# GpSimd waits for its gathers to land after every fourth one, in a DLRM tower whose grams take two samples a matmul

## The chip, the cores and the metric

The kernel runs on one core of a Trainium2 chip. The metric is the device time of one execution in microseconds; 621.26 us is the median of three runs of the kernel before (620.86 to 625.2). TensorE multiplies, VectorE (DVE) and ScalarE (ACT) work elementwise, GpSimd (POOL) issues the gathers here, and SyncE (SP) issues loads. They run at the same time and wait for each other by semaphores.

## The reference

For each of 2048 samples, 32 embedding rows of 128 floats are looked up, one in each of 32 tables; all 496 dot products between different rows of a sample are taken; 16 dense values are appended; and a network of three layers (512, 256, 1) follows.

```python
e = jnp.stack([tbl_0[ids[:, 0]], ..., tbl_31[ids[:, 31]]], axis=1)   # 2048 x 32 x 128
dot_products = jnp.einsum('bfd,bgd->bfg', e, e)
z = dot_products[:, iu, ju]                                          # pairs f < g
h = jnp.concatenate([z, dense_ctx], axis=1)                          # 2048 x 512
h = jnp.maximum(h @ W_top1 + b_top1, 0.0)                            # 512 x 512
h = jnp.maximum(h @ W_top2 + b_top2, 0.0)                            # 512 x 256
y = h @ W_top3                                                       # 256 x 1
```

## The kernel before, in words

Samples go in tiles of 128, and two tiles make a pair; there are 8 pairs, numbered 0 to 7. Everything is fp32 or fp32 split in two parts.

Of the 32 features, 12 (tables of 1000 rows) are looked up on TensorE: DVE compares the ids with row numbers (`compare`, L602) and makes a one-hot matrix, and TensorE multiplies it with the high and the low part of the table (`select`, L280), 32 matmuls for a unit of two features. These tables are loaded whole at the start, split by ACT (L537) and DVE (L636).

The other 20 features are gathered. GpSimd issues one indirect DMA per tile and feature (L240): 128 rows of 512 B, 64 KB. That is 320 gathers, in 80 chunks of four. A tile has five chunks, a pair ten. Chunk `c` of tile `t` lands in `gathered[:, t, ...]`, and each of its gathers raises the semaphore `chunk_in[t][c]` by 16. The buffer holds one pair: before GpSimd issues a chunk of pair p it waits (L236) until TensorE has transposed the same chunk of pair p - 1, which `chunk_turned` tells. So GpSimd may run one pair ahead. For pair 0 no such wait exists, and it waits for the ids only. In this text chunks are numbered through, 0 to 79, so chunk 10 is the first of pair 1.

TensorE takes a chunk by `turn` (L262): it waits for `chunk_in[t][c]`, transposes four 128x128 blocks into PSUM, and ACT moves them into `rows_T` (L458). When all rows of a tile stand there, the gram follows (`gram_part`, L299): one matmul for each two samples, 64 a tile, which the profile shows as 128 (each fp32 matmul stands in it twice). DVE transposes the grams (L613), and the layers of the network (L333, L341, L324) work on the pair before.

The order on every engine is written out by hand. On TensorE in pair 0: the six units with chunks 0 to 7 between them, chunk 8, the gram of tile 0 (called gram 0 below), chunk 9, a unit of pair 1, the gram of tile 1 (gram 1). In pairs 1 to 6, a loop: units and chunks in turn, layer 1 of the pair before, gram, chunk 7, layer 1, chunk 8, a unit, chunk 9, layer 2, gram, layer 3. In pair 7 chunk 9 (chunk 79 in all) is followed by layer 2, the last gram (`gram_singles`, L308), and all layers of the last pair (L407, L416, L424), with no gather after it.

Of the kernel before, what the change touches and what calls it, by code (L numbers as in the profile page):

```python
# [24 lines left out]
NC = len(CHUNKS)  # L25
PAIR = 2 * P
UNITS = N_SEL // 2
UNIT_SLOTS = 3
RAW_SLOTS = 4

# [32 lines left out]
def dlrm_tower(nc, dense, ids, ids_selected, tables_selected, tables_gathered,  # L63
# [6 lines left out]
    K1, K2, K3 = w1.shape[0] // P, h1_n // P, h2_n // P  # L70
    assert n_pairs >= 3 and (K1, K2, K3) == (4, 4, 2) and NC == 5 and UNITS == 6 and n_pairs >= 4

    with ExitStack() as ctx:
        def sb(name, shape, dt=F32):
            return ctx.enter_context(nc.sbuf_tensor(name, shape, dt))
# [4 lines left out]
        def sem(name):  # L80
            return ctx.enter_context(nc.semaphore(name))
# [7 lines left out]
        onehot = sb("onehot", [P, 2, K_HALF, 2, PAIR], F32R)  # L89
        id_rows = sb("id_rows", [P, UNIT_SLOTS, 2, PAIR], I32)  # L90
        tile_ids = sb("tile_ids", [P, n_tiles, N_GATH], I32)
# [49 lines left out]
        table_in = [sem(f"table_in{f}") for f in range(N_SEL)]  # L141
        id_row_in = [sem(f"id_row_in{s}") for s in range(UNIT_SLOTS)]
        first_ids_in = sem("first_ids_in")
        tile_ids_in = sem("tile_ids_in")
        chunk_in = [[sem(f"chunk_in{b}_{c}") for c in range(NC)] for b in range(2)]
# [23 lines left out]
        def at(i, o, per_pair, more=0):  # L169

            return i * per_pair + (o * per_pair + more)

        def known_first(i, o):
            return isinstance(i, int) and i + o == 0
# [3 lines left out]
        @block.sync  # L178
        def _(sp):
            def load_id_rows(i, o, u):  # L180

                slot = u % UNIT_SLOTS
                if u >= UNIT_SLOTS:
                    sp.wait_ge(onehot_ready, at(i, o, 2 * UNITS, 2 * (u - UNIT_SLOTS + 1)))
                elif not known_first(i, o):
                    sp.wait_ge(onehot_ready, at(i, o - 1, 2 * UNITS, 2 * (u + UNITS - UNIT_SLOTS + 1)))
                rows = ids_selected[2 * u:2 * u + 2, bass.ds(at(i, o, PAIR), PAIR)]
                sp.dma_start(id_rows[:, slot, :, :], rows.unsqueeze(0).broadcast_to([P, 2, PAIR])
                             ).then_inc(id_row_in[slot], 16)

            def load_table(f):

                if f >= RAW_SLOTS:
                    sp.wait_ge(table_ready, f - RAW_SLOTS + 1)
                sp.dma_start(raw(f)[0:SEL_P16, :], tables_selected[f, 0:SEL_P16, :]).then_inc(table_in[f], 16)
                sp.dma_start(raw(f)[SEL_P16:SEL_P, :], tables_selected[f, SEL_P16:SEL_P, :]
                             ).then_inc(table_in[f], 16)

            sp.dma_start(row_no[:, :], row_numbers).then_inc(row_no_in, 16)
            load_id_rows(0, 0, 0)  # L200
            load_table(0)
            load_table(1)
            load_id_rows(0, 0, 1)
            load_table(2)
            sp.dma_start(ident[:, :], identity).then_inc(ident_in, 16)
            load_table(3)
            for u in range(2, UNITS):
                load_id_rows(0, 0, u)
                load_table(2 * u)
                load_table(2 * u + 1)  # L210
            sp.dma_start(mask[:, :, :], upper_mask).then_inc(consts_in, 16)
            for q in range(4):

                sp.dma_start(dense_sb[32 * q:32 * q + 32, :, :],
                             dense.rearrange("(t s q) k -> q s t k", s=P // 4, q=4)[q]).then_inc(consts_in, 16)
            for src, dst in ((w1.rearrange("(k p) n -> p k n", p=P), w1_sb[:, :, :]),
                             (w2.rearrange("(k p) n -> p k n", p=P), w2_sb[:, :, :]),
                             (w3, w3_sb[:, :]), (b1, b1_sb[:, :]), (b2, b2_sb[:, :])):
                sp.dma_start(dst, src).then_inc(weights_in, 16)
            with sp.Fori(0, n_pairs - 1) as i:  # L220
                for u in range(UNITS):
                    load_id_rows(i, 1, u)
            sp.wait_ge(out_stored, n_pairs * 16)

        @block.gpsimd
        def _(pool):
            for p in range(n_pairs):
                for t in range(2):
                    if p == 0 and t == 0:
                        pool.wait_ge(first_ids_in, 16)  # L230
                    elif p == 0:
                        pool.wait_ge(tile_ids_in, 16)
                    for c, (first, n) in enumerate(CHUNKS):
                        if p > 0:

                            pool.wait_ge(chunk_turned, 2 * NC * (p - 1) + NC * t + c + 1)  # L236
                        pool.nop(nofuse=True)
                        for g in range(first, first + n):
                            slot_id = tile_ids[:, 2 * p + t, g:g + 1]
                            nc.gpsimd.indirect_dma_start(  # L240
                                gathered[:, t, g, :], None, tables_gathered[g],
                                bass.IndirectOffsetOnAxis(ap=slot_id, axis=0)).then_inc(chunk_in[t][c], 16)

        @block.tensor
        def _(pe):
            def turn(i, o, cc):
# [4 lines left out]
                if cc == 1 and not known_first(i, o):  # L251

                    pe.wait_ge(sel_moved, at(i, o, UNITS, 1))
                elif cc == 3 and known_first(i, o):
# [462 lines left out]
```

## Time and profile before

| what | value |
|---|---|
| runs of the kernel before | median 621.26 us, 620.86 to 625.2 |
| the profiled execution, its own time | 625.16 us |
| its span, first to last instruction | 623.2 us |
| busy: TensorE matmul, GpSimd, DVE, ACT | 459.8, 325.7, 259.0, 126.5 us |
| mean granted clock of TensorE | 0.863 |

The span counts from the first instruction of the program to the last; 2.0 us of the execution lie outside it. Busy times add up instructions of one engine and overlap those of others. GpSimd's busy time is that of 320 gathers (issuing alone, not the transfer).

### The profile page before, as it was taken

To read this page: it belongs to the slowest core of one execution; us is meant where nothing else is said; L and a number is where in the kernel's file an instruction comes from. 1 tells how busy PE (TensorE), PEld (TensorE's weight loads), DVE (VectorE), ACT (ScalarE), POOL (GpSimd) and SP (SyncE) were. 2 spreads that over 40 slices of the span, in tenths; PEclk is the share of its full clock that TensorE was granted. 3 is DMA by queue.
4 is the path that set the end of the run, shared out by engine and by line. 5 is a ranking of instruction groups with operands and counts; after the bars stand their busy time and mean duration, and the time that the engine had idled before them with its cause. 6 is when DMAs were issued, how large, how long until landed. Compare 5 with 4: busy or idle time off the path is not lost.

```text
span 623.2 us, 11060 instructions
## 1 busy us (share of the span) xinstructions
PE 459.8 (74%) x4564; PEld 410.9 (66%) x4564; DVE 259.0 (42%) x489; ACT 126.5 (20%) x220; POOL 325.7 (52%) x324
## 2 busy tenths in 40 slices
PE   0675311597877796977967796977968878779998
PEld 0675200597766694867857795857858776669977
DVE  2695000186332562436523472425425463328340
ACT  2352000021310221112301221112212212103323
POOL 6887777155654575436646556436656556440000
PEclk9998555597978988878979978779979979689999
DMA  7995322022312232113322233113521234120000
GB/s 160 244 229 167 105 51 55 9 54 75 77 50 52 51 81 71 34 38 71 78 49 58 55 71 79 31 42 56 96 51 38 56 71 88 33 51 18 1 3 1
DMA packets 31292, 42.08 MB, mean 68 GB/s; under 512 B 11076, under 2 KB 24140, under 8 KB 31272
## 3 DMA queue, kind: packets, MB, share of 16 engines
q1 hardware_dynamic: 18936, 20.64, 15.6%
q0 software_dynamic: 10240, 20.99, 14.1%
q10 hardware_dynamic: 2096, 0.17, 0.3%
q8 instruction: 14, 0.23, 0.2%
q14 instruction: 6, 0.05, 0.0%
HBM read 41.77 MB, written 0.01 MB: 67 GB/s over the span
## 4 chain that ended last, share of the span: by engine, by line
PE 53%; issue 18%; another core or an unknown queue 13%; POOL 7%; DVE 4%; DMA 2%; ACT 2%; DVEq 0%; POOLq 0%
PE sel_ps L280 19%; PE gram_ps L299 17%; PE work_ps L333 7%; POOL gathered L240 7%; PE work_ps L262 5%; DVE onehot L602 3%; DMA gathered<-table,tile_ids 2%; PE work_ps L324 2%; ACT rows_T L458 1%; DVE pairs L613 1%; PE work_ps L407 1%; PE work_ps L316 1%; PE work_ps L416 1%; PE work_ps L341 1%
## 5 line engine op out<-in xcount | busy, mean ns | idle before, releaser
L240 POOL DMA_INDIRECT gathered<-table,tile_ids x320 | 325.5, 1017 | 230.6 <-PE work_ps L262 96.0
L280 PE MATMUL sel_ps<-onehot,table_hi 125*128 125x256 f32 x768 | 204.6, 303 | 48.6 <-DVE onehot L602 22.7
L602 DVE TENSOR_SCALAR onehot<-id_rows,row_no 128x512 fp32r<-128x512 int32 x384 | 159.8, 483 | 132.1 <-remote 88.7
L280 PE MATMUL sel_ps<-onehot,table_lo 125*128 125x256 f32 x768 | 199.6, 296 | 0.0
L280 PEld LDWEIGHTS sel_ps<-onehot,table_hi 125*128 125x128 f32 x768 | 158.2, 206 | 51.2 <-issue 34.1
L299 PE MATMUL gram_ps<-rows_T 128*64 128x64 f32 x1920 | 105.0, 258 | 92.9 <-issue 86.0
L299 PEld LDWEIGHTS gram_ps<-rows_T 128*64 128x64 f32 x1920 | 86.7, 167 | 112.8 <-issue 112.5
L280 PEld LDWEIGHTS sel_ps<-onehot,table_lo 125*128 125x128 f32 x768 | 158.2, 206 | 0.0
L613 DVE STREAM_TRANSPOSE pairs<-gram_ps 32x1024 f32<-32x1024 f32 x60 | 74.7, 1246 | 196.2 <-PE gram_ps L299 195.4
L458 ACT ACTIVATE rows_T<-work_ps 128x512 f32<-128x512 f32 x80 | 47.3, 593 | 192.4 <-PE work_ps L262 136.4
L262 PE MATMUL work_ps<-ident,gathered 128*128 128x128 f32 x320 | 54.5, 296 | 14.2 <-DMA gathered<-table,tile_ids 9.8
L467 ACT ACTIVATE rows_T<-sel_ps 128x512 f32<-128x512 f32 x48 | 30.6, 636 | 169.7 <-PE sel_ps L280 85.8
L333 PE MATMUL work_ps<-x,w_sb 128*128 128x256 f32 x224 | 55.4, 392 | 4.3 <-issue 4.2
L262 PEld LDWEIGHTS work_ps<-ident,gathered 128*128 128x128 f32 x320 | 40.1, 151 | 22.4 <-DMA gathered<-table,tile_ids 10.0
L333 PEld LDWEIGHTS work_ps<-x,w_sb 128*128 128x128 f32 x224 | 42.6, 199 | 14.4 <-issue 9.6
L341 PE MATMUL work_ps<-x,w_sb 128*128 128x256 f32 x112 | 25.3, 379 | 0.0
L341 PEld LDWEIGHTS work_ps<-x,w_sb 128*128 128x128 f32 x112 | 20.7, 190 | 2.5
L474 ACT ACTIVATE x<-work_ps 128x512 f32<-128x512 f32 x16 | 17.9, 1116 | 10.8 <-PE work_ps L316 5.5
L482 ACT ACTIVATE x<-work_ps,b_sb 128x256 f32<-128x256 f32 x28 | 11.8, 472 | 27.2 <-PE work_ps L333 27.2
L499 ACT ACTIVATE y_sb<-work_ps 1x256 f32<-1x256 f32 x7 | 2.6, 378 | 58.4 <-PE work_ps L324 58.4
L316 PE MATMUL work_ps<-ident,pairs 128*128 128x128 f32 x64 | 9.7, 274 | 1.4 <-ACT y_sb L499 1.4
L324 PE MATMUL work_ps<-x,w_sb 128*1 128x256 f32 x28 | 10.5, 515 | 0.0
(26 smaller groups left out, 88.1 us busy)
## 6 DMA issues: line engine op xcount, KB each, us to landing
id_rows<-ids_selected SPq DMA_DIRECT2D x48, 256.0 KB
gathered<-table,tile_ids POOLq DMA_INDIRECT x320
pairs<-tables_selected SPq DMA_DIRECT2D x6, 448.0 KB
x<-tables_selected SPq DMA_DIRECT2D x6, 448.0 KB
w_sb<-w SPq DMA_DIRECT2D x1, 1024.0 KB
w_sb<-w SPq DMA_DIRECT2D x1, 512.0 KB
pairs<-tables_selected SPq DMA_DIRECT2D x6, 52.0 KB
x<-tables_selected SPq DMA_DIRECT2D x6, 52.0 KB
```

The source lines that it names most:

```text
L240: nc.gpsimd.indirect_dma_start(gathered[:, t, g, :], None, tables_gathered[g], bass.IndirectOffsetOnAxis(ap=slot_id, axis=0)).then_inc(chu ...
L262: last_op = nc.tensor.transpose(work_ps[:, chunk_bank[cc], g, :], gathered[:, t, first + g, :], ident[:, :])
L280: last_op = nc.tensor.matmul(sel_ps[:, u % 2, e, :], part[0:SEL_P, 2 * u + e, k, :], onehot[0:SEL_P, h, kk, e, :], start=(e == 0 and k == ...
L299: last_op = nc.tensor.matmul(gram_ps[64 * j:64 * j + 64, 64 * s:64 * s + 64], rows, rows, start=True, stop=True)
L324: last_op = nc.tensor.matmul(layer_ps(1, 0)[0:1, :], w3_sb[:, k:k + 1], x2[:, k, :], start=(k == 0), stop=(k == K3 - 1))
L333: last_op = nc.tensor.matmul(layer_ps(0, n), w1_sb[:, k, first:first + P], x0[:, k, :], start=(k == 0), stop=(k == K1 - 1))
L341: last_op = nc.tensor.matmul(layer_ps(0, n), w2_sb[:, k, n * P:(n + 1) * P], x1[:, k, :], start=(k == 0), stop=(k == K2 - 1))
L458: nc.scalar.activation(rows_T[:, t, :, N_SEL + first:N_SEL + first + n], work_ps[:, chunk_bank[cc], 0:n, :].rearrange("p f s -> p s f"), A ...
L467: nc.scalar.activation(rows_T[:, :, :, 2 * u:2 * u + 2].rearrange("p t s e -> p (t s) e"), sel_ps[:, u % 2, :, :].rearrange("p e s -> p s ...
L474: nc.scalar.activation(x0[:, :, t * P:(t + 1) * P].rearrange("p k (s q) -> p k q s", q=4), work_ps[:, bank, :, :].rearrange("p k (q s) -> ...
L602: last_op = nc.vector.tensor_scalar(onehot[:, h, kk, :, :].rearrange("p e s -> p (e s)"), id_rows[:, slot, :, :].rearrange("p e s -> p (e ...
L613: last_op = nc.vector.transpose(pairs[quadrant, t, :, :], doubles()[quadrant, :, q % 2, :].rearrange("p s g -> p g s"))
```

## The change

After the fourth gather of each chunk GpSimd waits until the semaphore of that chunk has its full count, that is, until the four transfers have landed; a `nop` carries the wait. `BURST` is 4, and every chunk has four gathers, so the wait stands at the end of each of the 80 chunks. Nothing else is changed.

```diff
+BURST = 4
 ...
                         for g in range(first, first + n):
                             slot_id = tile_ids[:, 2 * p + t, g:g + 1]
                             nc.gpsimd.indirect_dma_start(
                                 gathered[:, t, g, :], None, tables_gathered[g],
                                 bass.IndirectOffsetOnAxis(ap=slot_id, axis=0)).then_inc(chunk_in[t][c], 16)
+                            if (g + 1) % BURST == 0:
+
+                                pool.wait_ge(chunk_in[t][c], 16 * n * p + 16 * (g + 1 - first))
+                                pool.nop(nofuse=True)
```

GpSimd's instructions of pair 0, first tile, before (`chunk_in0_1` is the semaphore of tile 0, chunk 1; a row with x19 is 19 gathers without a wait):

```order
L240 DMA gathered<-table,tile_ids 128x128 [waits first_ids_in]
L240 DMA gathered<-table,tile_ids 128x128 x19
L240 DMA gathered<-table,tile_ids 128x128 [waits tile_ids_in]
L240 DMA gathered<-table,tile_ids 128x128 x19
L240 DMA gathered<-table,tile_ids 128x128 [waits chunk_turned]
L240 DMA gathered<-table,tile_ids 128x128 x3
```

And the same place after the change:

```order
L241 DMA gathered<-table,tile_ids 128x128 [waits first_ids_in]
L241 DMA gathered<-table,tile_ids 128x128 x3
L241 DMA gathered<-table,tile_ids 128x128 [waits chunk_in0_0]
L241 DMA gathered<-table,tile_ids 128x128 x3
L241 DMA gathered<-table,tile_ids 128x128 [waits chunk_in0_1]
...
L241 DMA gathered<-table,tile_ids 128x128 [waits chunk_in0_4,tile_ids_in]
L241 DMA gathered<-table,tile_ids 128x128 x3
...
L241 DMA gathered<-table,tile_ids 128x128 [waits chunk_in1_4,chunk_turned]
```

No gather has moved; the two runs of 20 gathers are cut into ten of four, and from pair 1 on, where each chunk waited for `chunk_turned` alone, it waits for the landing of the chunk ahead of it too. The other engines' instructions are the same ones in the same order.

## Rows read from the trace of the kernel before

**Rows 1.** The page: busy time of engines, slices of the span, the chain's shares.

```profile
PE   0675311597877796977967796977968878779998
POOL 6887777155654575436646556436656556440000
PEclk9998555597978988878979978779979979689999
DMA  7995322022312232113322233113521234120000
PE 53%; issue 18%; another core or an unknown queue 13%; POOL 7%; DVE 4%; DMA 2%; ACT 2%; DVEq 0%; POOLq 0%
```

**Rows 2.** Who waited for whom in the whole span: total us, times, longest us.

```profile
DVE onehot L602 <- remote: 88.7, 22, 6.3
PE gram_ps L299 <- issue: 86.0, 118, 2.6
POOL gathered L240 <- PE work_ps L262: 96.0, 22, 13.0
```

**Rows 3.** Windows, instructions of L299 alone: us, busy, clock, DMA.

```profile
70.20:121.70 51.50, 11.98 (x128) 9.87 (x128) 0.50 0.17 43
...
166.50:179.50 13.00, 7.68 (x128) 6.07 (x128) 0.80 0.23 62
193.50:202.80 9.30, 6.88 (x128) 5.86 (x128) 0.76 0.24 58
...
590.00:594.00 4.00, 3.95 (x128) 3.81 (x128) 1.00 0.02 4
```

**Rows 4.** Windows of the start: us, busy of PE, PEld, DVE, ACT, POOL, clock, DMA.

```profile
5.00:45.00 40.00, 20.86 (x152) 19.83 (x153) 26.93 (x48) 15.98 (x20) 32.69 (x25) 1.00 1.05 234
45.00:66.50 21.50, 10.04 (x71) 9.59 (x69) 9.84 (x21) 3.69 (x6) 16.93 (x16) 0.81 0.61 162
...
73.00:114.00 41.00, 4.56 (x18) 3.06 (x17) 0.00 (x0) 0.00 (x0) 28.36 (x30) 0.50 0.20 50
114.00:117.60 3.60, 1.05 (x4) 0.91 (x5) 0.00 (x0) 0.00 (x0) 0.00 (x0) 0.50 0.00 0
117.60:121.70 4.10, 4.04 (x71) 3.92 (x71) 0.00 (x0) 0.00 (x0) 0.00 (x0) 0.50 0.02 4
```

**Rows 5.** The chain of waits at the start and end: start us, us, what.

```profile
0.75 1.95 DMA tile_ids<-ids
...
54.13 13.11 DMA gathered<-table,tile_ids
67.28 1.11 PE work_ps L262 x4
...
599.55 0.63 PE work_ps L262 x4
...
621.42 0.27 ACT y_sb L576
```

**Rows 6.** Timeline of GpSimd: start us, busy us, idle before and its releaser.

```profile
3.60 1.08 POOL L240 DMA_INDIRECT gathered<-table,tile_ids  x1 [3.14 <-DMA tile_ids<-ids]
4.99 0.94 POOL L240 DMA_INDIRECT gathered<-table,tile_ids  x1 [0.30 <-issue]
...
109.50 0.95 POOL L240 DMA_INDIRECT gathered<-table,tile_ids  x1 [0.30 <-issue]
123.49 0.95 POOL L240 DMA_INDIRECT gathered<-table,tile_ids  x1 [13.03 <-PE work_ps L262]
...
555.67 0.94 POOL L240 DMA_INDIRECT gathered<-table,tile_ids  x1 [0.30 <-issue]
```

**Rows 7.** The gathers as a group, from 3 to 45 us.

```profile
L240 POOL DMA_INDIRECT gathered<-table,tile_ids x26 | 34.1, 1312 | 10.8 <-issue 7.6 <-DMA tile_ids<-ids 3.1
```

**Rows 8.** The same group from 200 to 560 us (five pairs).

```profile
L240 POOL DMA_INDIRECT gathered<-table,tile_ids x200 | 197.9, 989 | 160.4 <-PE work_ps L262 69.6 <-issue 57.3 <-remote 33.5
```

**Rows 9.** Windows behind the last gather of a run, columns as in rows 4.

```profile
111.00:111.80 0.80, 0.00 (x0) 0.00 (x0) 0.00 (x0) 0.00 (x0) 0.00 (x0) 0.50 0.30 82
111.80:123.40 11.60, 7.05 (x84) 6.70 (x85) 1.68 (x2) 0.60 (x1) 0.00 (x0) 0.51 0.01 1
...
557.20:558.40 1.20, 0.80 (x15) 0.79 (x16) 0.00 (x0) 0.00 (x0) 0.00 (x0) 0.50 0.38 120
558.40:559.50 1.10, 1.10 (x27) 1.10 (x25) 0.00 (x0) 0.00 (x0) 0.00 (x0) 0.50 0.00 0
```

## The prediction

> **What bounds the kernel now.** I began with the page. TensorE is the engine with the most work, yet from about 62 to 125 us its digits are 3, 1 and 1 while GpSimd's stay at 7 and its own clock is granted at half [rows 1]. The chain of waits is mostly TensorE's, but 18% of it is "issue", time in which an engine waited for nothing that is shown, and 13% hangs on a releaser that the profile can't name [rows 1]. The waits say where: TensorE's grams stood 86.0 us in "issue", and the one-hot compares 88.7 us for "remote" [rows 2].
>
> The windows of L299 show what goes with it. The last gram of this form, with no gather near it, takes 4.0 us for its 128 matmuls; one with two chunks of gathers beside it 13.0, one with a single chunk 9.3, and gram 0 takes 51.5 us [rows 3]. In gram 0 TensorE gets 18 matmuls done in 41 us while 30 gathers are issued, 4 in the next 3.6 us, when no DMA moves any more, and then 71 in 4.1 us [rows 4]. So TensorE hardly issues gram matmuls while gathers are under way, and in gram 0 it stays slow for some microseconds longer. The reader should take two facts from it: there is time to be won from the gathers' pacing, and GpSimd is not the bound, though near it: from 200 to 560 us it is busy for 197.9 us and idle for 160.4, of which 200 x 0.30 = 60 us are the gaps between gathers that wait for nothing [rows 6, 8].
>
> How far ahead do the gathers run? GpSimd starts its last one at 555.67 us; nothing moves after 558.4, and TensorE turns that chunk at 599.55 [rows 5, 6, 9]. The lead is 41 us.
>
> **The change, part by part.** The wait has no transfer of its own. It takes from GpSimd the right to issue a chunk while the last one is landing. What stands behind it on that engine is the next chunk, and behind that chunk TensorE. I cost a chunk, then add 80 of them.
>
> Issue. In the steady part a gather is busy 0.989 us in the mean, with 0.30 between two: 4 x 0.989 + 3 x 0.30 = 4.86 us [rows 6, 8]. This was paid before.
>
> Landing, from the end of the fourth issue until the count is full. Where nothing else moves: the last issue before the pause ends at 109.50 + 0.95 = 110.45, packets still move in 111.0 to 111.8 and none after, so 0.6 to 1.35 us [rows 6, 9]. Beside other work: the last issue of all ends at 556.61, and packets move until at most 558.4, so up to 1.8 us [rows 6, 9]. Id loads run beside most chunks, so I take 1.7.
>
> Waking. GpSimd's first gather starts at 3.60, and the ids that it waited for landed at 0.75 + 1.95 = 2.70: 0.90 us, where a gather that waits for nothing starts 0.30 after the last one [rows 5, 6]. I take 0.9.
>
> A chunk then costs 4.86 + 1.7 + 0.9 = 7.46, say 7.45 us, between 4.86 + 1.2 + 0.9 = 6.96 and 4.86 + 1.8 + 0.9 = 7.56. Ten of them are 74.5 us a pair. A pair takes 360 / 5 = 72 us now (rows 8 hold 200 gathers in 360 us). GpSimd becomes the bound, by a little.
>
> The Trainium skill, DMA: Bandwidth & Descriptors, section "Anatomy of one DMA — SWDGE (gpsimd) path", gives a GpSimd DMA a fixed cost of about 2.0 us and bytes / 436 GB/s on top: for 64 KB an estimate of 2.15 us from issue to landing. The trace's quiet case is 0.95 of issue and up to 1.35 more, 2.3, which agrees; by the page a chunk would be 3 x 1.25 + 2.15 + 0.9 = 6.8 us, an estimate, and the whole a faster kernel; the price of landing beside other traffic is what it leaves out, and here most chunks land so.
>
> The start. From 5 to 45 us the DMA engines are full (share 1.05), and a gather's issue takes 1.312 us [rows 4, 7]: four with gaps are 6.15. What landing takes there no row tells directly; it is at least the quiet 1.2 us, and the one transfer that the chain went through took 13.11 from its issue at 54.13, so up to 12.2 [rows 5]. Before, this was hidden, since GpSimd went on issuing. I take 6.5, about the middle: the low end is from idle DMA engines, the high end from a stretch with the weight loads in it, and this is neither. A chunk is then 6.15 + 6.5 + 0.9 = 13.5, and four end at 3.6 + 4 x 13.5 - 0.9 = 57. The fifth falls into the weight loads (share 0.61 from 45 to 66.5 [rows 4]): 5 + 5 + 0.9, 68. Five more at 7.4 end at 105. So chunk 8 is there at about 98 us where TensorE turned the last of its waited-for chunks from 67.28 on [rows 5], and gram 0 starts some 28 us later. For chunk 9 I keep 95 to 112.
>
> The steady part. Chunks 10 to 79 are 70 x 7.45 = 521.5 us, and chunk 79 lands at 105 + 521.5 = 626.5. The 41 us of lead are gone on the way, by 0.25 us a chunk and by the start. TensorE turns it at once, and what follows is what followed before: from 599.55 to the end of the span, 23.65 us [rows 5]. The span is 650, the profiled execution's own time 652 with the 2.0 us around it. The profiled run of before lies 3.9 us above the median of its three (625.16 against 621.26); allowing for half of it, I say **650 us**.
>
> TensorE's own path doesn't add to that, as far as rows tell. Behind gram 0 lie 623.2 - 121.7 = 501.5 us. With gram 0 started at 98 and as fast as the last one even at twice its time, 106 + 501.5 = 608; with gram 0 as slow as it was, 98 + 51.5 + 501.5 = 651, no more than GpSimd's path. What the pauses give TensorE in its grams (13.0 and 9.3 us against 4.0 [rows 3]) makes it wait longer for the next chunk. This gain is real in my count and worth nothing.
>
> **The rivals.**
>
> *A pause is quiet time, and landing costs the quiet price* (no measurable change). For it: only four gathers are ever in flight. Against: before, a chunk's last gather had little of its own kind ahead of it either (it landed within 1.35 us in the quiet stretch, with gathers issued all along [rows 9]), so the excess comes from id loads, which stay. At 7.0 to 7.1 us a chunk: 105 + 70 x 7.05 + 23.65 + 2 = 624.
>
> *The faster side: TensorE freed, and GpSimd just keeps up.* The place is the grams. If pauses let the matmuls through, gram 0 falls from 51.5 to about 10 us and the fourteen later ones, with gathers beside them, from about 11 towards 7, some 50 us; "remote" waits of DVE shrink too [rows 2]. TensorE's path is then about 608 - 50 = 558, and GpSimd's decides again. It is below the time of before only if a chunk costs under 7.0 us, that is, if GpSimd is issuing again within 2.1 us of the end of its fourth issue; at 6.8, 105 + 476 + 25.65 = 607. For it speaks the quiet stretch, against it the landing bound of 1.8 in rows 9 and the wake-up of 0.9.
>
> *Gram 0 does not recover in the pauses.* TensorE still crawled at 4 matmuls in 3.6 us with no DMA moving at all [rows 4], and a pause now has only 0.9 of waking, 0.95 of issue and part of a microsecond without packets. Before, the crawl ended when GpSimd stopped at chunk 19 to wait for chunk 9 being turned. After, that stop comes at 105 + 9 x 7.45 = 172; gram 0 would end 6 + 4 us behind it, at 182, 60 us later than it did. GpSimd then needs 61 x 7.45 more, to 637, and the end is 637 + 23.65 + 2 = 663, or by TensorE's path 182 + 501.5 + 2 = 685: 673. Against it: later grams with gathers beside them lose 5 to 9 us each and not 47, and are over soon after their gathers [rows 3].
>
> *The wait doesn't hold GpSimd* (621, no change): the instruction's form is that of the wait for `chunk_turned`, which held it for 13.03 us in rows 6. I give it next to nothing.
>
> **How the numbers follow.** Forecast (GpSimd's path at 7.25 to 7.56 us a chunk, start as worked out, 636 to 660): 0.62. Gram 0 stuck (663 to 685): 0.12. Quiet price (618 to 630): 0.15, of which 0.01 falls out of the 1% band above. Faster side: 0.08. What is left, 0.03, is a slower kernel for a reason that I don't see. Range: from the quiet price's lower half to the middle of the stuck case, **618 to 674**. A measurement of this kernel tells little under 1%, 6.2 us. Faster by over 1% 0.08, within 1% 0.14, slower by over 1% 0.78.
>
> **What would show it.** In the profile after, GpSimd should have a gap of about 2.6 us (2.3 to 2.7) before every chunk, by the landing of gathers, and hardly any for `chunk_turned` from pair 1 on; its chunks should come 7.0 to 7.6 us apart, pairs 70 to 76. TensorE's transposes (L262) should wait for gathers in most turns, not in one or two. Chunk 8 should be turned at 90 to 105 us, and the last gather be issued at about 625 less 1.7, with some 24 us behind its landing. Gram 0 should take 8 to 30 us. I am wrong if TensorE never waits for gathers in the last pairs; if landing is over 2.2 us in the mean (70 chunks make 7 us of each 0.1); or if the chain at the end goes through grams and "issue" and not through GpSimd.

## The result, and the profile after

The changed kernel takes 653.21 us in the median of ten runs (648.34 to 656.24), against 621.06 us for the kernel before (619.0 to 625.2). The ratio is 1.0504, with a 95% interval of 1.0466 to 1.0543. The forecast was 650. The profiled execution has a span of 652.0 us and took 653.9. Some executions of the same kernel run some per cent slower than the rest, and in what follows a ratio leaves such runs out where a median in microseconds may hold them.

The page after, with the lines that answer to [rows 1]:

```profile
span 652.0 us, 11140 instructions
PE   0835357776888777877887767886878767897757
POOL 2445544555554544555545545554555454555520
PEclk9977868877889878898897879988889889898779
DMA 33%; POOL 33%; issue 17%; PE 13%; another core or an unknown queue 4%; ACT 0%; POOLq 0%
```

GpSimd's digits were 6 to 8 at the start and swung between 3 and 7 after it; now they are 4 and 5 from one end to the other, but for the first and last two slices. An engine that is half busy, evenly, and on two thirds of the chain together with the transfers that it waits for is one that waits at regular intervals. TensorE's hole from 62 to 109 us, digits of 3, 1 and 1, is gone (the prediction has it last to 125, but the slice from 109 on had a 5), and the unnamed releaser has shrunk from 13% to 4% of the chain.

Who waited for whom, whole span, answering to [rows 2]:

```profile
PE work_ps L267 <- DMA gathered<-table,tile_ids: 127.1, 45, 10.1
...
PE gram_ps L304 <- issue: 25.3, 48, 1.1
```

TensorE's grams stood 86.0 us in "issue" and stand 25.3 now. In their place TensorE waits 127.1 us for gathers, 45 times. The windows of the grams say the same, gram 0 first (columns as in [rows 3]):

```profile
90.50:97.90 7.40, 6.19 (x128) 5.61 (x128) 0.77 0.16 40
154.40:163.70 9.30, 7.52 (x128) 6.62 (x128) 0.55 0.16 39
181.40:188.70 7.30, 5.04 (x128) 4.29 (x128) 1.00 0.15 38
606.50:615.30 8.80, 6.74 (x128) 6.44 (x128) 0.69 0.13 35
```

Gram 0 takes 7.4 us where it took 51.5. The last one of this form, which had no gathers beside it and took 4.0, now has some and takes 8.8: GpSimd's lead is gone.

GpSimd's timeline at chunk 9 and at the last chunk, 79, answering to [rows 6]:

```profile
90.20 0.95 POOL L241 DMA_INDIRECT gathered<-table,tile_ids  x1 [2.32 <-DMA gathered<-table,tile_ids]
...
617.30 0.95 POOL L241 DMA_INDIRECT gathered<-table,tile_ids  x1 [0.30 <-issue]
620.67 0.94 POOL L241 DMA_INDIRECT gathered<-table,tile_ids  x1 [2.43 <-PE work_ps L267]
```

The second gap is put down to TensorE's transpose, but that is only the event nearest in time: the count that GpSimd waits for became full, and TensorE started on it as well. The chain shows it (start us, us, what), and how the kernel ends:

```profile
617.30 2.56 DMA gathered<-table,tile_ids
619.90 0.67 PE work_ps L267 x4
...
620.67 0.94 POOL gathered L241
...
624.42 2.51 DMA gathered<-table,tile_ids
626.98 1.12 PE work_ps L267 x4
628.09 4.37 PE work_ps L346 x16
```

Chunk 78 landed at 617.30 + 2.56 = 619.86, GpSimd was issuing again at 620.67, and TensorE turned both chunks within 0.05 us of their landing.

### The profile page after: what moved, and what is told of

Its sections match the earlier page's. It is cut to its first block, busy times and chain, and to the rows that moved or that the text cites. A ratio compares the mean times of both kernels' runs of the same rounds, so it can differ in the third digit from the quotient of the medians.

```text
span 652.0 us, 11140 instructions
## 1 busy us (share of the span) xinstructions
PE 469.0 (72%) x4564; PEld 422.7 (65%) x4564; DVE 260.5 (40%) x489; ACT 129.1 (20%) x220; POOL 325.2 (50%) x324
## 4 chain that ended last, share of the span: by engine, by line
DMA 33%; POOL 33%; issue 17%; PE 13%; another core or an unknown queue 4%; ACT 0%; POOLq 0%
POOL gathered L241 33%; DMA gathered<-table,tile_ids 32%; PE work_ps L267 4%; PE work_ps L346 3%; PE gram_ps L304 2%; PE sel_ps L285 2%; PE work_ps L412 1%; PE work_ps L329 1%; PE work_ps L421 1%; PE gram_ps L313 0%; DMA tile_ids<-ids 0%; ACT rows_T L463 0%; PE work_ps L321 0%; POOLq L247 0%
## 5 line engine op out<-in xcount | busy, mean ns | idle before, releaser
L285 PE MATMUL sel_ps<-onehot,table_hi 125*128 125x256 f32 x768 | 210.8, 309 | 20.7 <-DVE table_lo L641 17.5
L285 PE MATMUL sel_ps<-onehot,table_lo 125*128 125x256 f32 x768 | 204.9, 301 | 0.0
L285 PEld LDWEIGHTS sel_ps<-onehot,table_hi 125*128 125x128 f32 x768 | 163.4, 213 | 22.9 <-DVE table_lo L641 17.5
L267 PE MATMUL work_ps<-ident,gathered 128*128 128x128 f32 x320 | 61.0, 321 | 128.0 <-DMA gathered<-table,tile_ids 127.1
L304 PE MATMUL gram_ps<-rows_T 128*64 128x64 f32 x1920 | 90.4, 259 | 27.8 <-issue 25.3
L304 PEld LDWEIGHTS gram_ps<-rows_T 128*64 128x64 f32 x1920 | 81.1, 171 | 38.6 <-issue 37.9
L472 ACT ACTIVATE rows_T<-sel_ps 128x512 f32<-128x512 f32 x48 | 30.1, 626 | 145.1 <-PE sel_ps L285 109.2
L338 PE MATMUL work_ps<-x,w_sb 128*128 128x256 f32 x224 | 53.5, 394 | 0.0
L338 PEld LDWEIGHTS work_ps<-x,w_sb 128*128 128x128 f32 x224 | 44.1, 203 | 5.8
L346 PE MATMUL work_ps<-x,w_sb 128*128 128x256 f32 x112 | 34.3, 475 | 0.0
L346 PEld LDWEIGHTS work_ps<-x,w_sb 128*128 128x128 f32 x112 | 27.3, 250 | 5.2
L641 DVE TENSOR_TENSOR table_lo<-x,table_hi 125x1024 fp32r<-125x1024 f32 x6 | 7.3, 1223 | 13.3 <-ACT table_hi L542 13.3
L641 DVE TENSOR_TENSOR table_lo<-pairs,table_hi 125x1024 fp32r<-125x1024 f32 x6 | 7.2, 1223 | 13.3 <-ACT table_hi L542 13.3
```

The source lines that it names most:

```text
L267: last_op = nc.tensor.transpose(work_ps[:, chunk_bank[cc], g, :], gathered[:, t, first + g, :], ident[:, :])
L285: last_op = nc.tensor.matmul(sel_ps[:, u % 2, e, :], part[0:SEL_P, 2 * u + e, k, :], onehot[0:SEL_P, h, kk, e, :], start=(e == 0 and k == ...
L304: last_op = nc.tensor.matmul(gram_ps[64 * j:64 * j + 64, 64 * s:64 * s + 64], rows, rows, start=True, stop=True)
L338: last_op = nc.tensor.matmul(layer_ps(0, n), w1_sb[:, k, first:first + P], x0[:, k, :], start=(k == 0), stop=(k == K1 - 1))
L346: last_op = nc.tensor.matmul(layer_ps(0, n), w2_sb[:, k, n * P:(n + 1) * P], x1[:, k, :], start=(k == 0), stop=(k == K2 - 1))
L472: nc.scalar.activation(rows_T[:, :, :, 2 * u:2 * u + 2].rearrange("p t s e -> p (t s) e"), sel_ps[:, u % 2, :, :].rearrange("p e s -> p s ...
```

## The experiments

The runs were made on three occasions, perhaps on different chips; the kernel before took 620.5 us in the first and 608.6 and 609.6 in the others. So each is given as a ratio to the kernel before on the same chip. All are edits of GpSimd's loop in the kernel before, with `k` the chunk's number, unless said otherwise.

**Waits in chunks 9 to 18 alone.**

```diff
+                        if 9 <= k <= 18:
+                            pool.wait_ge(chunk_in[t][c], 16 * n * (p + 1))
+                            pool.nop(nofuse=True)
```

> Only the ten chunks 9 to 18 end with the wait, those issued beside gram 0 and gram 1. Theory A (the wait costs GpSimd 2.4 us a chunk and the whole change is slower only because GpSimd's path of 80 chunks sets the end; the pauses themselves free TensorE's grams): GpSimd's lead of 41 us absorbs 10 x 2.4 = 24 us, gram 0 falls from 51.5 to 7 to 12 us, the rest is as before: 621 - 42 = 575 to 585 us. Theory B (gram 0 was freed by the slow first eight chunks, which changed what was in flight before it started, not by pauses during it): gram 0 still takes 40 us or more, 615 to 625 us.

Measured: 1.0103 (1.0076 to 1.013), 628.43 us. Gram 0 was freed, 9.5 us, and the kernel is 1% slower all the same; neither theory had that. The windows of L303 (the grams) show why:

```profile
69.30:78.80 9.50, 7.13 (x128) 6.53 (x128) 0.70 0.14 35
86.40:93.10 6.70, 6.59 (x128) 6.42 (x128) 0.57 0.22 54
154.90:209.10 54.20, 11.42 (x128) 9.05 (x128) 0.56 0.19 47
```

The gram that is stuck is now the fourth one. After chunk 18 GpSimd had fallen back, so all its `chunk_turned` waits were met in advance, and it issued chunks 19 to 29, 44 gathers, in one run from 142.9 to 197.6 us. TensorE got through its gram when that run was over. Windows of all engines over the same stretch (PE, PEld, DVE, ACT, POOL, clock, DMA):

```profile
150.00:198.00 48.00, 10.93 (x55) 7.91 (x54) 1.67 (x4) 1.44 (x3) 36.06 (x39) 0.57 0.25 58
198.00:202.00 4.00, 0.53 (x2) 0.18 (x1) 0.00 (x0) 0.00 (x0) 0.00 (x0) 0.50 0.07 16
202.00:209.10 7.10, 4.99 (x88) 4.81 (x89) 0.02 (x1) 0.00 (x0) 0.00 (x0) 0.56 0.00 0
```

It is the picture of gram 0 in [rows 4] again, 55 matmuls in 48 us, then 2 in 4 us and then 88 in 7, at another place. GpSimd's lead is not free: it is rebuilt in one run, and TensorE crawls for as long.

**A wait for the chunk before.**

```diff
+                        if k > 0:
+                            t1, c1 = divmod((k - 1) % (2 * NC), NC)
+                            pool.wait_ge(chunk_in[t1][c1], 16 * n * ((k - 1) // (2 * NC) + 1))
+                            pool.nop(nofuse=True)
```

> After each chunk GpSimd waits for the landing of the chunk before that one, so at most eight gathers are ever in flight, yet outside the start it never has to stop. Theory A (the pause matters): gram 0 stays at 45 to 52 us, later grams at 9 to 13, 615 to 625 us. Theory B (how many gathers are in flight matters, those piled up in the start above all): gram 0 falls under 15 us and the time to 575 to 590 us.

Measured: 1.0096 (1.0063 to 1.013), 626.83 us, and gram 0 as stuck as ever:

```profile
67.40:124.40 57.00, 14.10 (x128) 10.54 (x128) 0.50 0.17 45
```

Theory A holds. Gathers piled up from the start are not it, nor is the added wait instruction: beside gram 0 the waits made no break, and 40 gathers were issued in one run from 64.8 us on. The number in flight at that place was not varied by this. Where a gather takes 2.5 us from issue to landing and one is issued every 1.25 us, only about two are in flight, with the limit of eight or without it.

**A wait after every second chunk.**

```diff
+                        if k % 2 == 1:
+                            pool.wait_ge(chunk_in[t][c], 16 * n * (p + 1))
+                            pool.nop(nofuse=True)
```

> The wait stands after every second chunk, 40 waits for 80. Theory A: GpSimd needs 2 x 4.86 + 0.3 + 2.4 = 12.4 us for two chunks, 62 us a pair, under the 72 of a pair, so it no longer sets the end; pauses come half as often, gram 0 takes 10 to 20 us, and the time is 570 to 600 us. Theory C (waits cost the kernel in another way than by GpSimd's path, by the start or by contention): half of the loss stays, 630 to 640 us.

Measured: 1.0044 (0.9986 to 1.0103), 624.23 us, six runs from 612.58 to 628.33 of which the profiled one is the shortest. Theory A had 570 to 600 and fails here. GpSimd's path is indeed no bound (its last chunk landed some 40 us ahead of TensorE in the profiled run), but with eight gathers in a row the grams are slow again where they meet them:

```profile
143.70:157.80 14.10, 7.75 (x128) 6.29 (x128) 0.76 0.29 58
246.60:260.80 14.20, 7.43 (x128) 6.00 (x128) 0.73 0.23 56
297.20:302.10 4.90, 4.19 (x128) 3.94 (x128) 1.00 0.51 63
```

**Waits from chunk 19 on**, `if k >= 19:` with the same two lines.

> The start is that of the kernel before, the 61 chunks from 19 on end with the wait. Theory A: the start with its stuck gram 0 (51 us) comes back; chunk 19 starts at 123.5 as before, and 61 x 7.55 = 461 more end at 584, with 24 us behind them 608 to 612 by GpSimd's path, 600 to 612 by TensorE's with grams of 6.5 to 9 us in place of 9 to 13: 605 to 615 us. Theory C: the steady part alone carries a loss of its own, 635 us or more.

Measured: 0.9992 (0.9956 to 1.0027), 619.71 us, some 5 us over what theory A gave. In its profile chunk 79 was issued from 583.36 on and the span was 615.2.

Theory A had gram 0 stuck for 51 us, since up to chunk 18 this is the kernel before. It took 19.5 us, from 99.8 on. The standstill had come earlier, in the units, and chunk 19 was issued at 120.59 us, near the 123.49 of before. Windows of all engines, this run first and then the kernel before:

```profile
46.00:60.00 14.00, 0.94 (x3) 0.57 (x2) 0.00 (x0) 0.00 (x0) 7.69 (x9) 0.50 0.17 42
...
46.00:60.00 14.00, 9.04 (x62) 8.59 (x60) 8.12 (x18) 3.25 (x5) 11.26 (x10) 0.88 0.66 181
```

So where TensorE is held up beside the first long run of gathers differs between two executions of the same instructions. That gram 0 is the place is no rule.

**Waits from chunk 9 on**, `if k >= 9:`, made later than the others to price the start.

> The changed kernel without the waits in chunks 0 to 8, so that the start is that of before and chunk 9 lands at 69 in place of 96.5 us. Theory A: GpSimd's path is 69 + 70 x 7.55 + 23.7 + 2 = 623 us, and the price of the start is what it is short of 653: 26 to 30 us. If the start costs nothing (TensorE's own path is as long): 645 us or more.

Measured: 626.37 us, 1.0231 (1.0134 to 1.0329) on a chip where the kernel before took 609.6. GpSimd's path comes out within 4 us of its sum, 623. The nine waits at the start are thus worth 653 - 626 = 27 us. This subtracts times of two occasions; by the ratios it would be 0.027 of 621, 17 us. The two profiles speak for 27: chunk 9 starts at 62.49 in place of 90.20, 27.7 us earlier, and from there to the start of chunk 79 it is 528.2 us against 530.5, so this path hardly depends on the chip.

**A wait after every second gather**, `BURST = 2` in the changed kernel.

> The changed kernel with a wait after every second gather, two a chunk. Theory A (GpSimd's path sets the end, each wait costs it 2.4 us less the 0.3 of a gap): a chunk takes 7.55 + 2.1 = 9.65 us, chunk 9 lands at 96 + 10 x 3 or so = 125, the last at 125 + 70 x 9.65 = 800, and the end is 824 to 830 us. If the loss came from elsewhere (the start, contention) it would not double: under 700 us.

Measured: one run, 838.54 us, 8 more than the upper end. Whole span, the gathers as a group:

```profile
L241 POOL DMA_INDIRECT gathered<-table,tile_ids x320 | 319.7, 999 | 489.0 <-DMA gathered<-table,tile_ids 354.3 <-PE work_ps L267 76.6 <-issue 54.9
```

Idle time of GpSimd is 489.0 us; busy and idle are 808.7 of 836.7. From the start of chunk 9 (118.14) to that of chunk 79 (802.45) a chunk takes 9.78 us, where 9.65 was taken; over 70 chunks that makes 9 us, about the miss. The wait costs about what it was taken to cost, by GpSimd's path.

**No gathers beside grams.** No wait for landing; GpSimd may not issue between given points of TensorE's program.

```diff
                             pool.wait_ge(chunk_turned, 2 * NC * (p - 1) + NC * t + c + 1)
+                            cc = NC * t + c
+                            if cc >= 7 or (p == 1 and cc >= 1):
+                                pool.wait_ge(gram_done, 2 * p)
+                            elif cc >= 5 or p == 1:
+                                pool.wait_ge(gram_done, 2 * p - 1)
```

> No wait for landing. Instead a chunk may not be issued between the two points where a gram begins and ends: in pair p chunks 5 and 6 wait for the gram of tile 0 of the pair before, chunks 7 to 9 for that of its tile 1; in pair 1 chunk 0 waits for gram 0 and the others for gram 1. Theory D (TensorE's grams are starved as long as GpSimd issues gathers without a break, so that the lead which GpSimd builds is paid by TensorE in the gram): grams fall to 4 to 5 us, gram 0 to under 15, the grams' 90 us of loss go and some waits for gathers come, 520 to 570 us. Theory E (the time is only moved: what is not lost in the grams is lost in the units by late signals, as the stuck stage of 54 us moved from gram 0 to gram 3 when chunks 9 to 18 alone had waits): 605 to 625 us.

Measured: 1.0143 (1.0079 to 1.0206), 617.94 us. Theory D fails and E holds: the grams of pairs 1 to 7 take 3.9 to 4.1 us, gram 0 takes 6.2, and the kernel is no faster. The windows of all engines:

```profile
104.00:148.50 44.50, 5.66 (x20) 4.23 (x20) 2.96 (x5) 1.22 (x2) 32.72 (x35) 0.56 0.23 57
148.50:154.00 5.50, 0.00 (x0) 0.00 (x0) 0.09 (x1) 0.00 (x0) 0.00 (x0) 0.50 0.00 0
154.00:172.00 18.00, 16.29 (x136) 15.67 (x138) 10.40 (x26) 5.78 (x10) 8.76 (x8) 0.82 0.30 71
```

TensorE is now stuck in the units, 20 matmuls in 44.5 us, while GpSimd issues 35 gathers in a row (of a run of 48). And the chain shows what it looks like there: the compares of DVE wait for a signal of TensorE, until 114.00 and until 153.91.

```profile
100.94 13.03 another core or an unknown queue
...
116.99 36.90 another core or an unknown queue
```

TensorE's timeline beside that of DVE says more:

```profile
100.42 0.28 PE L285 MATMUL sel_ps<-onehot,table_lo 125*128 125x256 f32 x1
...
114.00 1.70 DVE L607 TENSOR_SCALAR onehot<-id_rows,row_no 128x512 fp32r<-128x512 int32 x4 [13.05 <-remote]
```

By the program the compare at 114.00 waits for nothing of TensorE's that comes after the matmul of 100.42, and ACT's copy of the same unit (L472) also starts at 114.00. TensorE itself had gone on with the next unit at 101.08. So two things are held up while gathers are issued: TensorE's next instruction ("issue"), and its signals to other engines, here by 13 us. That the 13% on a nameless releaser in [rows 1], and the 88.7 us that the compares waited for "remote" in [rows 2], are such late signals too is likely, but was not followed piece by piece.

**What the gathers cost altogether.** Only pair 0 is gathered:

```diff
-                        for g in range(first, first + n):
+                        for g in range(first, first + n) if p == 0 else ():
...
-                pe.wait_ge(chunk_in[t][c], at(i, o, 16 * n, 16 * n))
+                pe.wait_ge(chunk_in[t][c], 16 * n)
```

> Leaves out the 280 gathers of pairs 1 to 7 (TensorE turns the rows of pair 0 again, so most of the output is that of other samples); all other work stays. It prices everything that gathers cost TensorE. Theory D: all grams 4 to 5 us, signals on time, a pair takes 58 to 62 us in place of 72, gram 0 starts at 67 us as before and ends at about 75: 480 to 510 us. Theory F (grams and signals are slow for a reason of their own, gathers only happen beside them): above 600 us.

Measured: 0.7155 (0.7118 to 0.7192), 436.28 us, faster than theory D had it. The page's busy digits of TensorE and its busy line:

```profile
PE 389.3 (90%) x4564; PEld 365.3 (84%) x4564; DVE 258.8 (60%) x489; ACT 125.1 (29%) x220; POOL 51.5 (12%) x44
PE   0458816999999999999999999999999999999988
```

Without 280 of its gathers the kernel takes 172 us less than 608.6. Not all of that is standstill: TensorE's busy time is 389.3 us here at a mean granted clock of 0.980, and 459.8 at 0.863 in the profile of before, so some matmuls take longer beside gathers too. No run prices the clock apart. The id loads, 256 KB each and issued by SP, are all still there and leave TensorE's digits at 9.

**GpSimd busy with something else.** In the kernel above, GpSimd clears a scratch tile where the gathers stood.

```diff
+                        for _ in range(2 * n if p > 0 else 0):
+                            nc.gpsimd.memset(scratch[:, :], 0.0).then_inc(scratch_set, 1)
+                            done += 1
+                            pool.wait_ge(scratch_set, done)
+                            pool.nop(nofuse=True)
```

> As the kernel with gathers for pair 0 only, but where the gathers of pairs 1 to 7 stood GpSimd clears a scratch tile, eight times a chunk, so it is busy and moves nothing (the output is that of other samples here too). If GpSimd's being busy starves TensorE: grams of 9 us and more and a stuck gram 0, near 600 us. If it is the gathers' descriptors and packets: as without gathers, 480 to 520 us.

Measured: one run, 514.55 us, and the time can't be read as the price of a busy GpSimd's effect on TensorE, because DVE's compares went from 483 to 821 ns beside the memsets and became the bound:

```profile
L610 DVE TENSOR_SCALAR onehot<-id_rows,row_no 128x512 fp32r<-128x512 int32 x384 | 287.9, 821 | 20.6 <-DMA id_rows<-ids_selected 11.7 <-PE sel_ps L288 7.9 <-issue 0.7
```

The grams can be read: 3.9 to 4.0 us each in pairs 1 to 7, beside a GpSimd that is 81% busy. GpSimd's being busy, with memsets at least, is not it.

**Every second chunk left out.**

```diff
+                        for g in range(first, first + n) if p == 0 or c % 2 == t else ():
...
+                if c % 2 == t:
+                    pe.wait_ge(chunk_in[t][c], at(i, o, 16 * n, 16 * n))
+                else:
+                    pe.wait_ge(chunk_in[t][c], 16 * n)
```

> Leaves out every second chunk of pairs 1 to 7, 140 gathers (TensorE turns rows of pair 0 for those features, so the output is that of other samples in part); no wait added. Without all 280 the kernel took 0.7155 of the time of before, 172 us less on a chip where that was 608.6. If each gather costs TensorE a share of its time, wherever it falls: half of that comes back, 0.84 to 0.88 of the time of before. If the loss comes from long runs of gathers that let GpSimd rebuild its lead (a stuck stage), it is over the half: 0.76 to 0.82.

Measured: 0.792 (0.7858 to 0.7981), 485.01 us. Half of the gathers gone gives back 0.208 of the 0.2845 that all of them cost, where a fixed loss a gather would give 0.142. The loss is not so much a gather; gram 0 is still stuck, 30.9 us, until 8.7 us after the end of GpSimd's first run of 60 gathers (at 92.2), and the grams that meet no gathers take 4.1 or less:

```profile
70.00:100.90 30.90, 10.81 (x128) 9.20 (x128) 0.50 0.16 41
106.00:110.10 4.10, 3.95 (x128) 3.84 (x128) 1.00 0.02 4
```

**A shorter break, as often.** From chunk 9 on GpSimd waits at the end of a chunk for its first three gathers. The fourth gets a semaphore of its own.

```diff
-                                bass.IndirectOffsetOnAxis(ap=slot_id, axis=0)).then_inc(chunk_in[t][c], 16)
+                                bass.IndirectOffsetOnAxis(ap=slot_id, axis=0)).then_inc(chunk_in[t][c] if g - first < 3 else fourth_in[t][c], 16)
+                        if k >= 9:
+                            pool.wait_ge(chunk_in[t][c], 48 * (p + 1))
+                            pool.nop(nofuse=True)
...
-                pe.wait_ge(chunk_in[t][c], at(i, o, 16 * n, 16 * n))
+                pe.wait_ge(chunk_in[t][c], at(i, o, 48, 48))
+                pe.wait_ge(fourth_in[t][c], at(i, o, 16, 16))
```

> From chunk 9 on GpSimd waits at a chunk's end for its first three gathers only; the fourth has a semaphore of its own, for which TensorE alone waits. The third gather ends its issue 1.25 us before the fourth, so the gap is 0.35 + 0.82 = 1.2 us in place of 2.4, and GpSimd's path is 69 + 70 x 6.3 + 25 = 535 us, no bound; but there is hardly a moment with nothing in flight. Theory G (TensorE is freed whenever GpSimd stops issuing, however shortly): losses in grams near those of the changed kernel, 38 us against 115, 545 to 575 us. Theory H (TensorE is freed only when all gathers have landed): grams and units stay starved, 610 to 625 us.

Measured: **0.9393 (0.9334 to 0.9453)**. The eight runs go from 570.95 to 593.41 us with a median of 578.21, and the slowest is below every run of the kernel before (604.39 to 612.91): faster than both kernels. (The medians alone give 0.948.) The profiled run is the slowest of the eight (span 591.5), so it is read for gaps and grams and not for its total. GpSimd's timeline:

```profile
202.90 0.94 POOL L241 DMA_INDIRECT gathered<-table,tile_ids  x1 [1.22 <-remote]
...
206.65 0.94 POOL L241 DMA_INDIRECT gathered<-table,tile_ids  x1 [0.30 <-issue]
208.68 0.94 POOL L241 DMA_INDIRECT gathered<-table,tile_ids  x1 [1.09 <-DMA gathered<-table,tile_ids]
```

The break is 1.14 us in the median of the 70 chunks, near the 1.2 worked out, with a gather still in flight; some are longer, up to 4.06, and the mean is 1.62. Gram 0 took 18.5 us and gram 1 11.2: more than with the full wait (7.4), far less than without (51.5). Theory H, that everything must have landed, is out. Theory G's 545 to 575 us holds three of the eight runs, but its reason fails, that the grams would lose nearly as little as in the changed kernel: in the profiled run the 15 grams take 164 us in all, against 192 before and 119 after the change, and the eighth of them took 21.5 us although no more than four gathers follow each other without a break:

```profile
276.40:297.90 21.50, 11.78 (x128) 8.97 (x128) 0.63 0.23 58
```

So a short break doesn't free TensorE, it loosens the hold on it: the 128 matmuls of a gram took 21.5 us there, and 51.5 to 57 in the unbroken runs.

Up to chunk 8 this kernel is the kernel before, so the 6% come from the breaks. The same start, on the same chip, with a full wait after each chunk gave 626 us: there GpSimd's path decides, here it doesn't. Set beside the wait after every second chunk, which gives GpSimd the same idle time a chunk in one piece of 2.4 us after eight gathers (a chunk takes 6.6 us in both), it says that short breaks after four gathers are worth more, 0.9393 against 1.0044. That kernel also waits in its start, but in the two profiled runs gram 0 ended at 86.6 us there and 86.2 here, so the start explains little of it.

## Why the prediction was right, step by step

**The bound moves to GpSimd's path: shown.** The chain at the end goes through landing, waking and issuing; the waits from 9, from 19 and after every second gather gave 626, 620 and 839 us where 623, 605 to 615 and 824 to 830 were expected by that path.

**The cost of a chunk: right, a little small.** Predicted 7.45 us. From the start of chunk 9 to that of chunk 79 are 620.67 - 90.20 = 530.47 us, 7.58 for each of 70. Of the terms, the landing of the last chunk took 624.42 + 2.51 - 625.37 = 1.56 us (taken as 1.7, bounds 1.2 and 1.8), and waking 620.67 - 619.86 = 0.81 (taken as 0.9). With 4 x 0.99 + 0.90 of issue such a chunk costs 7.2, less than the sum. The mean is above it: the gap before a chunk is 2.60 us in the mean of the 70, just the 1.7 + 0.9 of the prediction, though 59 of them are between 2.3 and 2.7 and the others go up to 6.15; and the issue of four is 4.97, not 4.86. That id loads make the long ones is likely and not shown. It is a spread and not a constant, and my 7.45 sat between the two. Pairs came 73.7 to 79.1 us apart, where 70 to 76 were foreseen.

**The start: the term that was mis-sized.** Predicted: four chunks at 13.5 us, chunk 8 turned at 98 and chunk 9 landed at 105. Only three chunks met full DMA engines, with gaps of 8.38, 7.73 and 6.66 us after them:

```profile
16.91 1.33 POOL L241 DMA_INDIRECT gathered<-table,tile_ids  x1 [8.38 <-DMA gathered<-table,tile_ids]
30.24 3.23 POOL L241 DMA_INDIRECT gathered<-table,tile_ids  x1 [7.73 <-DMA gathered<-table,tile_ids]
45.39 0.95 POOL L241 DMA_INDIRECT gathered<-table,tile_ids  x1 [6.66 <-DMA gathered<-table,tile_ids]
```

Less waking, landing took 7.6 us in the first (6.5 was taken), but the fourth chunk took 8.1 us in place of 13.5 and the fifth 7.0 in place of 10.9; the next ones went at 7.0 to 8.0. The mis-sized term is thus how many chunks meet full DMA engines, more than what one of them costs (13.2, 13.3 and 15.2 us for 13.5). Chunk 8 was turned at 89.5, and chunk 9, issued from 90.20, ended about 96.5: 8.5 us early. Over 70 chunks 0.13 us too little makes 9 us the other way. The two errors cancel, so part of the closeness to 653 is luck; the sum without it would have been within 10 us all the same.

**The tail: right.** 652.0 - 626.98 = 25.0 us against 23.65; the last turn took 1.12 where it had taken 0.63, and layer 2 (L346) 4.37 where it had taken 3.46, behind a TensorE that had waited.

**TensorE's gain in its grams is real and worth nothing: right.** The "issue" wait of the grams fell by 60.7 us, and 127.1 us of waiting for gathers stand against it.

**The rival that gram 0 doesn't recover in the pauses: excluded**, 7.4 us. **The quiet price: excluded by the mean**, 7.58 us a chunk, though not by every chunk: from 90.20 to 97.29 one took 7.09, its price. Its landing of 1.56 lies between its value (1.2 to 1.35) and mine (1.7). **The faster side**, which hung on the price of a break, turned out to be the useful one: not with the break of 2.4 us of this change, which lets GpSimd's path decide, but with one of 1.1 to 1.2.

**Where the reading of before was incomplete.** I took gram 0's 51.5 us for a loss of the grams, and some 50 us in the later grams with it, as something that pauses could win for them. Three runs say otherwise: with the gathers kept from the grams the units are stuck, with waits in chunks 9 to 18 the fourth gram is, and in the run with waits from 19 on the units were stuck before gram 0 without any change there. In all of them TensorE loses time for as long as GpSimd issues without a break, whatever TensorE is at, and in the kernel before the length of the run was set by GpSimd's lead: it issued until `chunk_turned` stopped it.

**Open:** why. Not a pile of gathers left from the start, not GpSimd's being busy with memsets, not the id loads by themselves; whether the number in flight matters was not tried. What is shared between the issuing of an indirect DMA and TensorE's instructions or signals no run here tells, and neither why a long run leaves TensorE slow for some 5 us after it ends (4 matmuls in 3.6 us in [rows 4], none in 5.5 us with the gathers kept off the grams) when a short one doesn't.

## What to carry to other kernels

A wait that paces an engine costs that engine's own path its full price each time: count chunks times (issue, landing, waking) to the end of the kernel, and compare it with the lead, before asking what the wait may free elsewhere. If an engine's instructions slow down whenever another one issues indirect DMAs, move or thin out the issuing and look where the slow stretch goes; if it only moves, try many short breaks before a few long ones, which here was 0.9393 against 1.0044. A prefetcher that may run far ahead isn't free either: it rebuilds its lead in one run.

## What was not expected of the hardware

- Indirect DMAs issued by GpSimd cost TensorE far more than their DMA share: 280 of them, at a DMA share of about 0.2, took the kernel from 436 to 609 us, and in the worst stretches TensorE did 20 matmuls in 44.5 us.
- TensorE's signals come late in such a stretch as well: DVE and ACT started at 114.00 us on work whose last matmul began at 100.42.
- GpSimd's first gather after a wait starts 0.81 us after the count is full; one that waits for nothing starts 0.30 us after the last.
- A compare of DVE (128x512) takes 821 ns in the mean beside GpSimd's memsets and 483 ns beside its gathers, or with gathers in pair 0 alone.
